# A two-layer relational graph kernel: bias folded by a unit vector, the norm in two parts, and single rows beside the reloads

**Profiler page.** How to read it: one execution, slowest core, us unless ns; L and a number is a source line. 1 busy time by engine, 2 the same in 40 slices (tenths; PEclk the granted TensorE clock), 3 DMA queues, 4 the chain that set the end, 5 groups by cost and what they waited for, 6 DMA issues and landing times.

```text
span 4072.2 us, 58075 instructions
## 1 busy us (share of the span) xinstructions
PE 2954.3 (73%) x9559; PEld 1956.4 (48%) x9559; DVE 1403.2 (34%) x2808; ACT 504.7 (12%) x942; POOL 2910.8 (71%) x3093
## 2 busy tenths in 40 slices
PE   8999787777887776667766666666666666666669
PEld 3444555555555444444444444444444444444447
DVE  6887223232232222222233333333333333333332
ACT  3333001010010000000011111111111111111110
POOL 1777777777777777777777777777777777777740
PEclk9999899999999888888888888878888888888889
DMA  6998444656555444444443344343443434434426
GB/s 199 339 349 305 145 135 157 188 187 202 180 176 174 143 130 140 138 131 140 137 119 116 115 117 117 114 116 114 116 116 114 117 114 117 117 114 116 116 83 182
DMA packets 281432, 615.70 MB, mean 151 GB/s; under 512 B 79643, under 2 KB 156165, under 8 KB 268806
## 3 DMA queue, kind: packets, MB, share of 16 engines
q0 software_dynamic: 147072, 401.80, 33.8%
q1 hardware_dynamic: 119042, 200.53, 14.3%
q10 hardware_dynamic: 14980, 10.48, 0.8%
HBM read 467.20 MB, written 145.35 MB: 150 GB/s over the span
## 4 chain that ended last, share of the span: by engine, by line
POOL 48%; issue 22%; PE 14%; DVE 8%; DMA 7%; ACT 0%; POOLq 0%; DVEq 0%; ACTq 0%; SPq 0%
POOL messages L681 48%; PE ps_sum L1646 7%; DMA messages<-table,rows_now 6%; PE ps_q L1550 4%; PE ps_q L1845 2%; DVE onehot L1149 2%; DVE onehot L1144 2%; DMA table<-table_out 1%; DVE h_block L1315 1%; DVE rows_now L1237 1%; DVE stats L1037 0%; DVE xn L1052 0%; PE ps_q L1691 0%; DVE h_block L1321 0%; DVE carry L1323 0%
## 5 line engine op out<-in xcount | busy, mean ns | idle before, releaser
L681 POOL DMA_INDIRECT messages<-table,rows_now x2728 | 2589.4, 949 | 832.2 <-issue 808.1
L1646 PE MATMUL ps_sum<-messages,onehot 128*128 128x256 f32 x5984 | 1791.6, 455 | 948.5 <-DMA messages<-table,rows_now 916.8
L1646 PEld LDWEIGHTS ps_sum<-messages,onehot 128*128 128x128 f32 x5984 | 1292.1, 224 | 1428.3 <-DMA messages<-table,rows_now 1079.0
L1550 PE MATMUL ps_q<-w_rel,x_t 128*128 128x512 f32 x1568 | 694.7, 596 | 3.1 <-ACT x_t L823 3.1
L1315 DVE TENSOR_TENSOR h_block<-ps_sum,carry 128x256 f32<-128x256 f32 x98 | 41.6, 425 | 1250.4 <-PE ps_sum L1646 1190.7
L1550 PEld LDWEIGHTS ps_q<-w_rel,x_t 128*128 128x128 f32 x1568 | 296.4, 192 | 338.7 <-issue 319.6
L1238 DVE TENSOR_TENSOR onehot<-ps_tr,edge_col 128x2048 f32<-128x2048 f32 x196 | 449.0, 2291 | 0.0
L681 POOL DMA_INDIRECT messages<-table,edge_row x264 | 250.6, 949 | 161.2 <-DMA table<-table_out 82.0
L1065 DVE TENSOR_TENSOR table_out<-ps_q,bias 128x512 f32<-128x512 f32 x196 | 135.6, 692 | 385.1 <-PE ps_q L1550 381.3
L1321 DVE TENSOR_TENSOR h_block<-h_block,ps_sum 64x256 f32<-64x256 f32 x98 | 41.6, 425 | 632.6 <-PE ps_sum L1646 632.6
L843 ACT ACTIVATE table_out<-table_out 128x512 f32<-128x512 f32 x196 | 118.4, 626 | 489.3 <-DVE table_out L1065 273.5
(11 more groups left out here) (214 smaller groups left out, 1425.4 us busy)
## 6 DMA issues: line engine op xcount, KB each, us to landing
table<-table_out SPq DMA_DIRECT2D x96, 1024.0 KB, 4.8
carried<-table SPq DMA_DIRECT2D x3968, 1.0 KB
carried<-table ACTq DMA_DIRECT2D x3968, 1.0 KB
messages<-table,rows_now POOLq DMA_INDIRECT x2728
spilled_messages<-messages SPq DMA_DIRECT2D x44, 512.0 KB, 5.9
messages<-spilled_messages SPq DMA_DIRECT2D x176, 128.0 KB, 3.0
w_rel<-slice_weights_t SPq DMA_DIRECT2D x50, 256.0 KB, 3.7
slice_weights_t<-weights_t SPq DMA_DIRECT2D x49, 256.0 KB, 2.5
```

What stands on the lines that cost most here:

```text
L681: pool.indirect_dma_start(out=target, out_offset=None, in_=table, in_offset=bass.IndirectOffsetOnAxis(ap=rows, axis=0)).then_inc(semaphore ...
L1550: last = mm(ps_q[c][:, :], x_t[:, slot, k * P:(k + 1) * P], w_rel[:, k, c * bank:(c + 1) * bank], start=(k == 0), stop=(k == 1))
L1646: last = mm(ps_sum[h][:, 0:dim], onehot[:, h, t, :], source, start=(t == 0), stop=(t == tiles[-1]))
```

**Starting point.**

| | before |
|---|---|
| time, median of 3 runs | 4073.57 us (4072.16 to 4081.15) |
| profiled execution: own time / span | 4074.14 us / 4072.2 us |
| granted TensorE clock, mean of the span | 0.879 |
| TensorE busy (PE) | 2954.3 us, 73% |
| GpSimd busy (POOL) | 2910.8 us, 71% |
| VectorE busy (DVE) | 1403.2 us, 34% |
| ScalarE busy (ACT) | 504.7 us, 12% |

**Reference program.**

```python
def rgcn_layer(x, W, b, src, dst, edge_type, num_nodes):      # 8 relations, 256x256 each
    xt = jnp.einsum('ni,rio->rno', x, W)
    msg = relu(xt[edge_type, src] + b)
    return segment_sum(msg, dst, num_segments=num_nodes)

x = x + rgcn_layer(rgcn_layer(layernorm(x), W0, b0, ...), W1, b1, ...)   # x [6250, 256], 200000 edges sorted by dst
x = x + ffn(layernorm(x))   # slice attention: softmax over 64 slices in 8 heads, tokens, attention, projection
```

**Change tried.** The bias is folded into the weights in another way: instead of one added to every element of the normalised row, one is added to its first element (a unit vector), and the first row of each weight matrix less the bias, spread over the partitions by one matmul per bank, is subtracted from the weights. The column means are no longer computed. The norm is split: the statistics of block n+3 are begun before the sorting work of block n, and finished in the next block. The sorting work starts in block 1 instead of block 3. And in every second iteration with reloads (11, 13, ... 31) the last tile comes as 128 carried rows, as in the iterations from 33 on, so that GpSimd gathers 23 tiles there instead of 24.

```diff
+    light = (after_spilled - first_spilled) // 2      # 11
+    first_light = first_spilled + 1                   # 11
-    carried1, carried2 = 2 * pairs1 + 1, 2 * pairs2 + 1
+    carried1, carried2 = light + 2 * pairs1 + 1, 2 * pairs2 + 1
...
+        first_rows = table_out[0:2, 0, :]
+        signs = weights_t[0:2, 0:P]
# SyncE
-            for n in range(bank // dim):
-                sp.dma_start(bias0_row[:, n * dim:(n + 1) * dim], b0.unsqueeze(0)).then_inc(s_bias0, 16)
+            by_rel = first_rows.rearrange("p (r o) -> p r o", r=rels)
+            sp.dma_start(by_rel[0:1], w0[:, 0:1, :].rearrange("r i o -> i r o")).then_inc(s_bias0, 16)
+            sp.dma_start(by_rel[1:2], b0.unsqueeze(0).unsqueeze(0).to_broadcast([1, rels, dim])).then_inc(s_bias0, 16)
             load_w(w0, s_w0)
...
-                with sp.Fori(0, 12) as i:
-                    load_spilled(i, first_spilled + 1)
-                    store_table(i + (staged + tab_blocks), i + staged, 0, table2)
-                    load_kept(i)
...
+                def carry_beside_reloads(m, kept):
+                    load_spilled(m, first_spilled, 2)
+                    store_table(m * 2 + (staged - 1 + tab_blocks), m * 2 + (staged - 1), 0, table2)
+                    if kept:
+                        load_kept(m)
+                    fetch(0, m * 2 + first_light, 0, 0, row_batch)
+                    load_spilled(m, first_spilled + 1, 2)
+                    store_table(m * 2 + (staged + tab_blocks), m * 2 + staged, 0, table2)
+                    fetch(0, m * 2 + first_light, 0, row_batch)
+                with sp.Fori(0, light) as m:
+                    carry_beside_reloads(m, True)
# GpSimd
-                with pool.Fori(2, after_spilled) as i:
+                with pool.Fori(2, first_spilled) as i:
                     gather_iteration(table1, i, first_quad=1)
+                with pool.Fori(0, light) as m:
+                    gather_iteration(table1, m * 2 + first_spilled, first_quad=1)
+                    gather_iteration(table1, m * 2 + first_light, first_quad=1, carries=True)
# ScalarE
-                with act.Fori(1, first_carried - 2) as k:
+                with act.Fori(1, first_light - 2) as k:
+                    end_table_block(k)
+                with act.Fori(0, light) as m:
+                    end_table_block(m * 2 + (first_light - 2), begin=0)
+                    end_table_block(m * 2 + (first_light - 1), finish=0)
+                for k in range(first_light - 2 + 2 * light, first_carried - 2):
                     end_table_block(k)
# VectorE
-            def layer_norm(source, target, m, free, plus_one=False):
+            def begin_norm(source):
                 step(vec.bn_stats(stats[:, :], source))
                 step(vec.bn_aggr(moments[:, :], stats[:, :]))
                 vec.tensor_scalar(moments[:, 1:2], moments[:, 1:2], LN_EPS, None, ALU.add).then_inc(s_var, 1)
+            def end_norm(source, target, m, free, unit=False):
                 dve.wait_ge(s_std, m + 1)
...
-                    step(vec.scalar_tensor_tensor(shift[:, :], moments[:, 1:2], rstd[:, :], moments[:, 0:1],
-                                                  ALU.mult, ALU.subtract))
+                last = vec.tensor_scalar(target, source, moments[:, 0:1], rstd[:, :], ALU.subtract, ALU.mult)
+                if unit:
+                    step(last)
+                    last = vec.tensor_scalar(target[:, 0:1], target[:, 0:1], 1.0, None, ALU.add)
+                last.then_inc(s_xn, 1)
...
+            begin_norm(res_at(2))
             for c in range(banks):
-                dve.wait_ge(s_w0_mean, c + 1)
+                dve.wait_ge(s_w0_shift, c + 1)
+                dve.wait_ge(s_w0[c], 32)
                 for half in range(2):
                     part = w_rel[:, half, c * bank:(c + 1) * bank]
                     last = vec.tensor_tensor(part, part, ps_q[c][:, :], ALU.subtract)
...
                 if n + 2 < blocks:
-                    layer_norm(res_at(n + 2), xn[:, :], n + 2, lambda: dve.wait_ge(s_tr, n + 2), plus_one=True)
+                    end_norm(res_at(n + 2), xn[:, :], n + 2, lambda: dve.wait_ge(s_tr, n + 2), unit=True)
+                if n + 3 < blocks:
+                    if n + 3 in (3, 13, 25, 37):
+                        dve.wait_ge(s_x[2 + (n + 3) // 12], 16)
+                    begin_norm(res_at(n + 3))
                 for piece in work:
                     piece()
...
-            first_block, by_block = 3, 4
+            first_block, by_block = 1, 4
# TensorE
+            pe.wait_ge(s_signs, 2)
+            pe.wait_ge(s_bias0, 32)
+            for c in range(banks):
+                mm(ps_q[c][:, :], signs, first_rows[:, c * bank:(c + 1) * bank], start=True, stop=True
+                   ).then_inc(s_w0_shift, 1)
             pe.wait_ge(s_pool_const, 10)
             for m in range(2):
                 pe.wait_ge(s_xn, m + 1)
                 transpose_block(xn, m, ps_tr).then_inc(s_tr, 1)
-            pe.wait_ge(s_mean_w, 2)
-            pe.wait_ge(s_bias0, 16 * (bank // dim))
-            for c in range(banks):
-                pe.wait_ge(s_w0[c], 32)
-                for k in range(2):
-                    mm(ps_q[c][:, :], mean_w, w_rel[:, k, c * bank:(c + 1) * bank], start=(k == 0), stop=False)
-                mm(ps_q[c][:, :], minus_row, bias0_row, start=False, stop=True).then_inc(s_w0_mean, 1)
...
-                with pe.Fori(0, after_spilled - first_spilled) as k:
-                    sum_block(k + first_spilled, reloaded=k)
+                with pe.Fori(0, light) as m:
+                    for odd in range(2):
+                        sum_block(m * 2 + (first_spilled + odd), reloaded=m * 2 + odd,
+                                  beside=(m, first_spilled + odd, odd))
```

More of the change, by code:

```diff
@@ L155, in build_program @@
         w_rel = sb("w_rel", [P, 2, row])
-        shift = sb("shift", [P, 1])
         bias1 = sb("bias1", [P, dim])
@@ L211, in build_program @@
         b_x_wide = weights_t[:, :]
-        bias0_row = logits[0:1, 0:bank]
-        mean_w = weights_t[:, 0:P]
-        minus_row = weights_t[0:1, P:2 * P]
+        first_rows = table_out[0:2, 0, :]
+        signs = weights_t[0:2, 0:P]
         mes = messages[:, :, :].rearrange("p t d -> p (t d)")
@@ L282, in build_program @@
         s_carried_act = [[sem(f"s_carried_act{layer}_{slot}") for slot in range(2)] for layer in range(2)]
-        s_mean_w = sem("s_mean_w")
-        s_w0_mean = sem("s_w0_mean")
+        s_signs = sem("s_signs")
+        s_w0_shift = sem("s_w0_shift")
         s_w0_folded = sem("s_w0_folded")
@@ L554, in load_kept, with load_spilled @@
                                  kept[bass.ds(i, 1)].rearrange("a p b d -> (a p) b d")).then_inc(s_x_again, 16)
-                def load_spilled(i, n):
+                def load_spilled(i, n, apart):
                     for h in range(HALVES):
-                        sp.wait_ge(s_used[h * half_quads], i + (n + 1))
+                        sp.wait_ge(s_used[h * half_quads], i * apart + (n + 1))
                         for t in range(QUAD):
@@ L561, in load_spilled @@
                             sp.dma_start(messages[:, h * TILES + t, :],
-                                         spill[bass.ds(i * (HALVES * QUAD) + at_tile, 1)].rearrange("a p d -> (a p) d")
+                                         spill[bass.ds(i * (apart * HALVES * QUAD) + at_tile, 1)].rearrange("a p d -> (a p) d")
                                          ).then_inc(s_reloaded[h], 16)
@@ L575, in _ @@
                     store_table(n + tab_blocks, n, 0, table2)
-                with sp.Fori(0, 1) as i:
-                    load_spilled(i, first_spilled)
-                    store_table(i + (staged - 1 + tab_blocks), i + (staged - 1), 0, table2)
-                with sp.Fori(0, 12) as i:
-                    load_spilled(i, first_spilled + 1)
-                    store_table(i + (staged + tab_blocks), i + staged, 0, table2)
-                    load_kept(i)
[L583 to L586, removed]
+                def carry_beside_reloads(m, kept):
[9 more added lines that the diff above has]
+                    carry_beside_reloads(m, True)
+                with sp.Fori(light, 12) as m:
+                    load_kept(m)
+                for n in range(staged - 1 + 2 * light, first_carried - 2):
                     store_table(n + tab_blocks, n, 0, table2)
@@ L649, in _ @@
         def _(pool):
+            pool.memset(signs, 1.0).then_inc(s_signs, 1)
+            pool.wait_ge(s_signs, 1)
+            pool.affine_select(out=signs, in_=signs, compare_op=ALU.is_ge, fill=-1.0, base=0, pattern=[[0, P]],
+                               channel_multiplier=-1).then_inc(s_signs, 1)
             pool.memset(ident[:, :], 0.0).then_inc(s_pool_const, 1)
@@ L1046, in layer_norm @@
                 step(vec.tensor_tensor(rstd[:, :], rstd[:, :], newton[:, :], ALU.mult))
-                if plus_one:
```

(52 more changed lines are left out.)

**Estimate beforehand.** GpSimd, issuing gathers back to back at about 1.25 us each, was taken to bound the kernel where the change acts. 4073.6 - 13.8 (11 gathers fewer) - 11 (earlier start) = 4049 us, range 4041 to 4060.

**Outcome.** New time over old: 0.9945, so faster.

| | before | after |
|---|---|---|
| time, median of 4 runs | 4072.86 us (4068.95 to 4081.15) | 4048.12 us (4044.86 to 4051.72) |
| ratio | 1 | 0.9945, 95% interval 0.9932 to 0.9957 |
| span of the profiled execution | 4072.2 us | 4050.0 us |
| GpSimd busy | 2910.8 us | 2892.9 us |
| TensorE busy | 2954.3 us | 2953.9 us |

What follows compares the result with a forecast made beforehand.

Steps and rivals of the forecast that it cites:

- The 11 gathers: GpSimd, eleven of the 22 iterations with reloads: 23 gathers instead of 24, at 1.25 us each, removing 13.8 us.
- The start: First table matmul at about 12 us, or 14 us, instead of 24.28 us; the gathers follow 11 us earlier.
- The base: Time of the kernel before, 4073.6 us, from which the forecast subtracted its two terms.
- The split norm: VectorE's wait for the square root shortens; counted at nothing, as GpSimd runs unbroken from its first gather.
- The way to a slower time: Late single rows stall the last quad, 3.5 us in each of 11 iterations, ending near 4087 us; chance of slower 0.04.

**Why the prediction was right.**

The main cause of the gain is that GpSimd, whose gathers run back to back from about 80 us to 3900 us, issues 11 gathers fewer (13.8 us) and starts about 5 us earlier (its first gather at 77.3 us instead of 82.0 us, the means of four traces with the new bias, norm and sorting, or with the norm alone joined again, and of three with the old ones). The forecast time, 4049 us, met the measured 4048.12 us. One of its two terms was right, the other too large; and the kernel it was counted from was measured slower than it later proved.

**The 11 gathers: right.** The forecast was 13.8 us, from 11 gathers at 1.25 us; in their place 128 single rows each come from the queues of SyncE and ScalarE. With the last tile of iterations 11, 13, ... 31 gathered by GpSimd again, and all else of the change kept, the kernel took 4064.39 us against 4047.68 us for the whole change beside it: 16.7 us. From the first to the last gather it was 16.1 us more, 13.8 us of them at the measured step of 1.2505 us. With the single rows alone put into the kernel before, it took 10.0 us less, with an interval of 7 to 17 us. The step between gathers was 1.2504 to 1.2507 us in seven traces, with rows and without.

**The start: right in its mechanism, too large in its size.** The forecast had the first table matmul at 12 to 14 us, because the four new matmuls were called short and given no time, and the gathers 11 us earlier. The first table matmul came at 18.44 us instead of 24.28 us, the first gather 4.1 us earlier in the traces of the two kernels. The step that failed is that the four matmuls were not short: at this point an instruction of 512 columns took some 0.9 us, so that they filled TensorE from 6.52 to 13.68 us, and the first block's transposes, ready at 7 us, stood behind them. ScalarE makes the second norm's root only after copying those transposes, so that norm and the subtraction from the weights moved back with them, to 17 us. With one of these matmuls computed instead of four, the first table matmul came at 13.51 us, the first gather at 71.95 us instead of 76.76 us, and the time fell by 4.2 us: this is most of what the forecast had too much. A smaller part went into the stretch from the first table matmul to the first gather: 57.3 us in all three traces with the old start, 58.3 to 59.7 us in the four with the new one. Its first eight matmuls took 6.66 us instead of 3.70 us. With the single rows undone, what the earlier start leaves is 4.4 us (interval 2 to 10 us).

**The earlier sorting, not tried alone.** The first gather needs the first sorted rows as well as the stored blocks, and the forecast gave the sorting no term. When VectorE wrote these rows, before and after:

```profile
79.05 0.23 DVE L1164 TENSOR_SCALAR edge_row<-onehot 128x64 int32<-128x64 int32 x1
```

```profile
61.27 0.23 DVE L1189 TENSOR_SCALAR edge_row<-onehot 128x64 int32<-128x64 int32 x1
```

Before, they were ready only some 2 us ahead of the first gather at 81.55 us; after, 16 us ahead of the one at 77.49 us. So the new way of shifting the weights and the sorting begun two blocks earlier may both have been needed for the earlier start; no run separates them.

**The base.** The forecast subtracted 24.8 us from 4073.57 us. In the trace of that kernel the gathers ran at 1.2534 us; run again, the same program showed 1.2506 us. Over some 3060 gathers that is 8.6 us that no change to this kernel accounts for; but other waits and the time after the last gather went the other way, and the two spans differ by 2.0 us. How much of the base the pace made is therefore not shown. In the later runs the kernel before had medians of 4068.5 to 4070.1 us, and the gain, whole change against kernel before on one chip, was 21.1 us. So the time was met partly by luck: the start was taken some 6 us too large, and the base was 3.5 to 5 us high.

**The split norm, counted at nothing.** Joined again, it cost 2.4 us in the median, inside the interval, and the first gather stayed at 77.31 us. It was said to shorten VectorE's wait for the square root. Between 50 and 430 us, in total us, times and longest, before, after, and after with the norm joined:

```profile
DVE rstd L1042 <- ACT std L816: 20.7, 44, 3.5
```

```profile
DVE rstd L1062 <- ACT std L828: 27.6, 14, 4.9
```

```profile
DVE rstd L1062 <- ACT std L828: 30.3, 44, 4.9
```

The waits became fewer, but against the kernel before their sum grew; against the joined norm it fell by 2.7 us. What shrank is TensorE's wait for normalised rows: 15.7 us before, 3.5 us after, 13.5 us with the norm joined. From about 80 us on GpSimd was running in any case.

**The way to a slower time.** It was argued that the single rows would delay the ReLUs and the last quad. The first half happened, the second only in a small way. Between 700 and 1350 us TensorE waited for, in total us, times and longest, first before, then after:

```profile
PE ps_sum L1646 <- DMA messages<-table,rows_now: 104.3, 66, 3.6
```

```profile
PE ps_sum L1674 <- DMA messages<-table,rows_now: 64.8, 35, 4.6
...
PE ps_q L1573 <- ACT x_t L835: 25.2, 10, 4.1
PE ps_sum L1674 <- DMA carried<-table: 7.3, 4, 1.9
```

The wait for the gathers is the slack that TensorE has. Some 33 us of it went to new waits, for ScalarE's copies and for the rows themselves. As long as the sum stays within that slack, GpSimd does not notice: its gathers show no step above 1.35 us between 700 and 1990 us. The Trainium skill's page "DMA: Bandwidth & Descriptors", section "Issuing engines are not separate DMA queues", says that DMAs from all three engines run on the same 16 DMA engines and interleave, and that issuing from several saves only the sequencers' time; by that, the rows could have slowed the gathers' landing. In this case issue time is what was saved (1.25 us of GpSimd for each tile), as the page has it, and the pace of the gathers did not move; when each gather landed was not read.

**Left open.** The two halves of the change alone gained 4.4 and 10.0 us, 14.4 us together, where the whole gained 21.1 us and the terms above make about 18.5 us. The intervals (2 to 10, 7 to 17, 13 to 27 us) allow it. The start of layer 1 varied by 3 us, and the time after the last gather by 4.6 us, between executions of one program or one start (from 3950 to 4000 us the granted clock was 0.90 in one trace of the kernel before and 0.80 in the other, which may be a part of that); these experiments do not tell a real joint gain from that spread.

**What to carry to other kernels.**

Where one engine issues without a gap for nearly the whole span, count its instructions and find its first: the rest of the kernel matters only through these two, as long as the others stay within their slack. An instruction placed early is not off the path when its engine takes its work in order, as TensorE did with the transposes here; look at what stands behind it, and take its duration from rows of that stretch and not of a later one. Before reading a few tenths of a per cent out of two traces, take the pace of the limiting instruction in each, and a second trace of the same program.

**What the runs showed of the hardware.**

- **The pace of the gathers differed between two executions of one program.** In one, 3064 gathers ran at 1.2534 us, in the other at 1.2506 us. Within the slower trace all stretches show it (1.2527 to 1.2538 us in stretches of 480 us), so it is not a wait at one place. What sets it, and whether it goes with the chip, was not found.
- **TensorE's first matmuls took twice as long, and for a varying time.** In three traces with the old start, instructions of 128x512 came some 0.9 us apart at first and 0.43 to 0.5 us apart from about 13.6, 14.9 and 19.5 us on, which moved the first table matmul between 23.52 and 26.45 us. TensorE ran there from about 10.5 us on without a pause. In two traces of the kernel after it was idle from 14.3 to 16.3 us and from 17.0 to 18.4 us, and the slow part lasted until about 24.5 and 22.9 us.
- **A batch of 32 single-row DMAs holds its issuing engine for 12 to 13 us**, 0.38 to 0.41 us a row. In the timeline of SyncE and ScalarE after, two such batches of ScalarE keep a copy and then the four ReLUs waiting:

```profile
1006.72 13.08 SPq L409 DMA_DIRECT2D carried<-table  x32
...
1006.98 12.33 ACTq L409 DMA_DIRECT2D carried<-table  x32
...
1019.35 0.22 ACT L835 ACTIVATE x_t<-ps_x 128x64 f32<-128x64 f32 x1 [16.88 <-issue]
...
1021.81 12.26 ACTq L409 DMA_DIRECT2D carried<-table  x32
...
1034.11 2.19 ACT L855 ACTIVATE table_out<-table_out 128x512 f32<-128x512 f32 x4 [14.54 <-issue]
```

Four batches are 128 rows and replace one gather of 1.25 us: about 50 us of two engines' issue for 1.25 us of the third. That pays here because those two had the time: no step between gathers grew beyond 1.35 us beside it.
